# A graph network on one core: VectorE's loop in turns of 14 pairs, and other row numbers in empty slots

### Which function is being tuned?

```python
# each layer: h = max(layernorm(x), 0); x = x + layer(h)
# layers 0, 1, 3: rows of h[src] are scaled, summed by dst, multiplied by W
out = segment_sum(h[src], dst, num_segments=n)
# layer 2: an edge network; its messages are summed by src
e = silu(concat([h[src], h[dst], radial], axis=1) @ We1 + be1)
e = silu(e @ We2 + be2)
e = e * sigmoid(e @ Wa + ba)
agg = segment_sum(e, src, num_segments=n)
```

### What does the change do?

VectorE's loop is unrolled by 14 pairs in place of 7, with 28 starts in one load, and the load stands behind the one-hots of the turn's first step. The empty slots are filled with records whose row number is `1 + 2t + 392p` (t counts 0 to 147 and repeats four times, p is the partition), key -1 and zeros, and ScalarE's Relu on the row numbers becomes a copy.

```diff
--- before.py
+++ after.py
@@ -44,6 +44,7 @@
 
 PAIRS = C // 2
 RING = 7
+TURN = 2 * RING
 CHUNK = 14
 CHUNKS = C // CHUNK
 CW = CHUNK * D
@@ -218,7 +219,8 @@
         strip = part(HALF_PAIRS).bitcast(F16)[:, 0:2 * HALF_PAIRS - 1]
         zeros16 = part(TPAD // 2).bitcast(F16)[:, 0:2 * BSTEP]
         bias_raw, bias_rest, bias_low = (part(BIAS_WIDE)[0:3, :] for _ in range(3))
-        minus = part(SLOTS)
+        filler = part(SLOTS)
+        filler_row = part(SLOTS // 4).bitcast(I32)
         wr_raw, wr_rest, wr_low = (part(D)[0:9 * RQ, :] for _ in range(3))
         wr_sum, wr_term = (part(4 * D)[0:9 * RQ, :] for _ in range(2))
         row_of_i = part(4).bitcast(I32)
@@ -297,7 +299,7 @@
         pad_clear, iota_done, setup_step, degree_rooted = (sem(n) for n in
                                                        ("pad_clear", "iota_done", "setup_step", "degree_rooted"))
         bias_split, rest_made, rows_split = sem("bias_split"), sem("rest_made"), sem("rows_split")
-        zero_ready, filled = sem("zero_ready"), sem("filled")
+        zero_ready, filler_ready, filled = sem("zero_ready"), sem("filler_ready"), sem("filled")
         signed, counts_made, counts_summed, bucket_step, buckets_flipped, group_hot, ranked, placed = (
             sem(n) for n in ("signed", "counts_made", "counts_summed", "bucket_step", "buckets_flipped", "group_hot",
                              "ranked", "placed"))
@@ -453,8 +455,9 @@
             sp.dma_start(xs_by_tile[NODE_REST:P, NODE_TILES, :], zero[0:P - NODE_REST, 0:D]).then_inc(x_copied, 16)
             sp.dma_start(xs_by_tile[:, NODE_TILES + 1, :], zero[:, 0:D]).then_inc(x_copied, 16)
             by_src_rows = by_src.rearrange("(p t) d -> p (t d)", p=P)
+            sp.wait_ge(filler_ready, 1)
             for k in range(4):
-                sp.dma_start(by_src_rows[:, k * SLOTS:(k + 1) * SLOTS], minus).then_inc(filled, 16)
+                sp.dma_start(by_src_rows[:, k * SLOTS:(k + 1) * SLOTS], filler).then_inc(filled, 16)
             sp.wait_ge(x_copied, X_COPIES)
             sp.wait_ge(filled, 16 * 4)
             sp.wait_ge(counts_plus, 1)
@@ -556,6 +559,7 @@
             nc.gpsimd.iota(tmpi[0], [[1, WP]], base=0, channel_multiplier=0)
             nc.gpsimd.iota(e_int[0][:, 0:1], [[0, 1]], base=0, channel_multiplier=1)
             nc.gpsimd.iota(e_int[0][:, 1:2], [[0, 1]], base=DUMP, channel_multiplier=1)
+            nc.gpsimd.iota(filler_row, [[2, SLOTS // 4]], base=1, channel_multiplier=C)
             nc.gpsimd.iota(row_of_i, [[-3, 4]], base=0, channel_multiplier=1)
             nc.gpsimd.memset(epsc[:, :], EPS)
             nc.gpsimd.memset(expo[:, :], -0.5).then_inc(iota_done, 1)
@@ -790,7 +794,7 @@
                     halves = smeta.bitcast(BF16).rearrange("p (t d) -> p t d", d=8)
                     if not (isinstance(q, int) and q < RQ):
                         act.wait_ge(pre_made, q - RQ + 1)
-                    nc.scalar.activation(q_int[slot], by_slot[:, four, 0], ACT.Relu)
+                    nc.scalar.copy(q_int[slot], by_slot[:, four, 0])
                     nc.scalar.copy(q_key[slot], by_slot[:, four, 1])
                     nc.scalar.copy(q_rad[slot].rearrange("p (w a k) -> p w a k", w=3, k=3),
                                    halves[:, four, 4:7].unsqueeze(1).to_broadcast([P, 3, 4, 3])).then_inc(rows_ready, 1)
@@ -852,7 +856,6 @@
             nc.vector.memset(bd_sd[:, :], 0.0)
             nc.vector.memset(ext[:, P:P + 2], 0.0).then_inc(weights_clear, 1)
             nc.vector.memset(ones[:, :], 1.0)
-            nc.vector.memset(minus, -1.0)
             nc.vector.memset(zero[:, :], 0.0).then_inc(zero_ready, 1)
             nc.vector.memset(negbig[:, :], -BIG)
             nc.vector.memset(ones16[:, :], 1.0)
@@ -865,6 +868,10 @@
 
             link = linker(dve, setup_step, 0)
             dve.wait_ge(iota_done, 1)
+            by_record = filler.rearrange("p (t d) -> p t d", d=4)
+            nc.vector.tensor_copy(by_record[:, :, 0], filler_row)
+            nc.vector.memset(by_record[:, :, 1], -1.0)
+            nc.vector.memset(by_record[:, :, 2:4], 0.0).then_inc(filler_ready, 1)
             link(nc.vector.tensor_copy(colf, tmpi[0][:, 0:P]))
             link(nc.vector.tensor_copy(col16[:, :], tmpi[0]))
             link(nc.vector.tensor_copy(pcol[:, :], e_int[0][:, 0:1]))
@@ -1220,22 +1227,27 @@
                         if not (isinstance(g, int) and 2 * g + j == 0):
                             dve.wait_ge(folded, 2 * g + j)
                         at = agg[:, bass.ds(starts[2 * slot + j], WD)]
-                        nc.vector.tensor_tensor(at, at, p_win[third[slot]][:, j * WD:(j + 1) * WD],
+                        nc.vector.tensor_tensor(at, at, p_win[third[slot % RING]][:, j * WD:(j + 1) * WD],
                                                 ALU.add).then_inc(folded, 1)
 
                 def turn_of(t, final=False, l=l):
 
-                    starts = nc.values_load_multi_w_load_instructions(
-                        window[0:1, bass.ds(t * (2 * RING), 2 * RING)], engines=(mybir.EngineType.DVE,), min_val=0,
-                        max_val=(C - WIN) * D,
-                        skip_runtime_bounds_check_because="the set-up keeps every start within 0..(C - WIN) * D")[1]
-                    for s in range(RING):
-                        if not (final and s == RING - 1):
+                    for s in range(TURN):
+                        nxt, at = t * TURN + s + 1, (s + 1) % RING
+                        more = not (final and s == TURN - 1)
+                        if more:
                             if l == L0:
-                                bucket_hots(t * RING + s + 1, (s + 1) % RING)
-                            window_one_hots(t * RING + s + 1, (s + 1) % RING)
-                            split_rows(t * RING + s + 1, (s + 1) % RING, t + (s + 1) // RING)
-                        fold(t * RING + s, s, starts)
+                                bucket_hots(nxt, at)
+                            window_one_hots(nxt, at)
+                        if s == 0:
+                            starts = nc.values_load_multi_w_load_instructions(
+                                window[0:1, bass.ds(t * (2 * TURN), 2 * TURN)], engines=(mybir.EngineType.DVE,),
+                                min_val=0, max_val=(C - WIN) * D,
+                                skip_runtime_bounds_check_because="the set-up keeps every start within 0..(C - WIN) * D"
+                            )[1]
+                        if more:
+                            split_rows(nxt, at, t * (TURN // RING) + (s + 1) // RING)
+                        fold(t * TURN + s, s, starts)
 
                 def stragglers(l=l):
 
@@ -1334,9 +1346,9 @@
                 window_one_hots(0, 0)
                 split_rows(0, 0, 0)
                 turn_of(0)
-                with dve.Fori(1, PAIRS // RING - 1) as t:
+                with dve.Fori(1, PAIRS // TURN - 1) as t:
                     turn_of(t)
-                turn_of(PAIRS // RING - 1, final=True)
+                turn_of(PAIRS // TURN - 1, final=True)
                 dve.wait_ge(folded, 2 * PAIRS * (KEYED[l] + 1))
                 with dve.If(any_missed > 0):
                     stragglers()
```

### What did one profiled run look like?

The page is one execution under the profiler, slowest core; times in us unless marked ns, Lnnn a source line. Parts: engine busy times, 40 slices in busy tenths (PEclk is TensorE's granted clock), DMA queues, the critical chain, the costliest instruction groups (busy, mean ns, idle before and its releaser), DMA issues.

```text
span 3993.5 us, 98552 instructions
## 1 busy us (share of the span) xinstructions
PE 2545.4 (64%) x29974; PEld 1973.2 (49%) x29974; DVE 2816.8 (71%) x7264; ACT 1412.5 (35%) x4558; POOL 2259.0 (57%) x2254
## 2 busy tenths in 40 slices
PE   5760266666564555556666677777776787555558
PEld 3430255555453454555444466666665554455547
DVE  8989887778897677776555456666654466677776
ACT  6982233333232111113333355555543343111102
POOL 0000366666677777777770077777664454777770
PEclk9995688888655555557778799999987899555559
DMA  6004211111343111114443344444468665111119
GB/s 154 0 19 162 88 23 23 24 23 23 110 162 121 25 26 26 26 26 138 154 148 144 150 104 100 99 100 100 96 83 69 115 226 193 26 26 26 26 26 257
DMA packets 320080, 346.40 MB, mean 87 GB/s; under 512 B 160381, under 2 KB 237328, under 8 KB 319888
## 3 DMA queue, kind: packets, MB, share of 16 engines
q1 hardware_dynamic: 248610, 286.43, 22.8%
q0 software_dynamic: 69120, 58.87, 12.1%
q10 hardware_dynamic: 2286, 0.31, 0.0%
HBM read 208.52 MB, written 149.69 MB: 90 GB/s over the span
## 4 chain that ended last, share of the span: by engine, by line
PE 24%; issue 22%; DVE 21%; POOL 13%; DMA 7%; ACT 7%; DVEq 5%; ACTq 1%; SPq 0%; POOLq 0%
POOL arena L595 7%; POOL edges_by_src L585 5%; PE psum L1434 4%; DMA arena<-table,arena 4%; DVE arena L1192 3%; ACT arena L678 3%; DVE aggregate L1223 3%; PE psum L1464 3%; DVEq L1228 3%; PE psum L1556 2%; DVE arena L1200 2%; PE psum L1590 2%; PE psum L1579 2%; PE psum L1498 2%; DVE arena L1209 2%
## 5 line engine op out<-in xcount | busy, mean ns | idle before, releaser
L595 POOL DMA_INDIRECT arena<-table,arena x1176 | 1133.7, 964 | 873.6 <-ACT arena L775 560.0
L1498 PE MATMUL psum<-arena 128*128 128x64 bf16 x14112 | 767.7, 228 | 536.4 <-DVE arena L1212 536.1
L1498 PEld LDWEIGHTS psum<-arena 128*128 128x128 bf16 x14112 | 682.7, 121 | 641.8 <-issue 525.3
L604 POOL DMA_INDIRECT arena<-table_b,arena x592 | 565.1, 955 | 474.5 <-ACT arena L795 304.0
L1223 DVE TENSOR_TENSOR aggregate<-aggregate,psum 128x256 f32 x1176 | 491.3, 418 | 82.8 <-DVE aggregate L1223 6.6
L585 POOL DMA_INDIRECT edges_by_src<-meta,position x392 | 436.0, 1112 | 146.5 <-issue 126.2
L1192 DVE TENSOR_SCALAR arena<-col,arena 128x512 bf16<-128x512 f16 x1176 | 375.4, 361 | 143.9 <-issue 100.3
L774 ACT COPY arena<-src_row 128x2 int32 (+1 forms) x588 | 111.9, 190 | 897.2 <-PE psum L1498 879.1
L782 ACT ACTIVATE arena<-psum,minus_big 128x196 bf16<-128x196 f32 x392 | 162.8, 420 | 353.9 <-PE psum L1527 353.9
L718 ACT ACTIVATE arena<-arena 128x896 f32<-128x896 f32 x112 | 106.4, 950 | 422.1 <-DVE arena L1125 422.1
L1525 PE MATMUL psum<-base_digit,select 98*128 98x196 f16 x784 | 147.9, 290 | 153.1 <-DVE arena L1200 152.6
(11 more groups left out here) (244 smaller groups left out, 5406.5 us busy)
## 6 DMA issues: line engine op xcount, KB each, us to landing
arena<-x_scratch SPq DMA_DIRECT2D x140, 448.0 KB, 4.1
arena<-table_a SPq DMA_DIRECT2D x592, 96.0 KB
x_scratch<-arena SPq DMA_DIRECT2D x84, 448.0 KB, 2.8
table<-aggregate SPq DMA_DIRECT2D x56, 448.0 KB, 2.6
table<-arena SPq DMA_DIRECT2D x56, 448.0 KB, 2.6
arena<-table,arena POOLq DMA_INDIRECT x1176, 2.5
table_a<-arena SPq DMA_DIRECT2D x28, 672.0 KB, 3.2
table_b<-arena SPq DMA_DIRECT2D x28, 448.0 KB, 4.0
```

The lines of the kernel that those rows point to most:

```text
L595: nc.gpsimd.indirect_dma_start(out=e_raw[slot][:, j * D:(j + 1) * D], out_offset=None, in_=table[l][:, :], in_offset=bass.IndirectOffsetOn ...
L604: nc.gpsimd.indirect_dma_start(out=q_b[slot][:, j * D:(j + 1) * D], out_offset=None, in_=table_b[:, :], in_offset=bass.IndirectOffsetOnAxi ...
L1498: last = nc.tensor.matmul(p_win[third[slot]][:, j * WD + b * D:j * WD + (b + 1) * D], e_win[third[slot]][:, j * WP + b * P:j * WP + (b + 1 ...
```

### What were the times without the change?

| | before |
|---|---|
| time, median of 3 runs | 4,012.66 us (3,997.85 to 4,019.09) |
| the profiled execution's own time, and its span | 3,995.37 us, 3,993.5 us |
| TensorE busy | 2,545.4 us, 64% |
| VectorE busy | 2,816.8 us, 71% |
| GpSimd busy | 2,259.0 us, 57% |
| ScalarE busy | 1,412.5 us, 35% |
| gathers of layers 0, 1 and 3 (L595) | 1,176, 964 ns each |
| gathers of layer 2 (L604) | 592, 955 ns each |

### What happened to the run time?

The edit saved 3.5% of the run time.

| | before | after |
|---|---|---|
| time, median of 4 runs each | 4,005.39 us (3,997.85 to 4,019.09) | 3,862.74 us (3,859.73 to 3,866.27) |
| ratio | | 0.9645, 95% interval 0.9623 to 0.9668 |
| profiled execution, and its span | 3,995.37 us, 3,993.5 us | 3,859.73 us, 3,857.9 us |

The account below looks back on a forecast made before the run. GpSimd was taken to pace the third layer where undisturbed, with one-row reads slowing its end, and VectorE to bound the first. Savings of 65 + 5 + 30 - 1, about 99 us off 4,012.66, gave 3,914 us, range 3,870 to 3,958.

Parts of the forecast that it names:

- the partly filled tiles of the third layer: Third layer, earlier in the stage: different rows in partly empty tiles may give 5 to 10 us; 5 in the sum.
- the first layer: VectorE's loop: 14 of 28 turns go at 2.6 us, 36 us; 30 us net, the load partly covered by one-hots.
- empty slots that all read one row: Third layer: Relu turns -1 into row 0, all lanes read one 256-byte row, and late gathers slow to 1.9 us.
- The late quads: Third layer's end: 98 late gathers at 1.25 to 1.31 us, 123 to 128 us in place of 190, 62 to 67 less.
- The other layers: Second and fourth layers: nothing expected; in the second, GpSimd runs at 1.28 us and a seven-slot ring hides VectorE's pause.
- The feared side: Doubled loop body refetches instructions, 42 turns lose 3 us each, the gather stays slow: 4,040 us; chance of slower 0.03.
- the set-up: Set-up: three small added VectorE instructions cost about 1 us.

### Why was the prediction right in kind and too small?

The forecast was 3,914 us, the kernel took 3,862.74. Two terms of the sum were mis-sized: the partly filled tiles of the third layer, put at 5 us and measured at 21.9, and the first layer, put at 30 us and measured at 49.2. Both mechanisms were as forecast. Of the 135.6 us that the span lost, the third layer gave 81.0 and the first 49.2.

**The main cause: empty slots that all read one row.** The forecast said that the empty slots of the third layer's order, all turned into row 0, slow its gathers, and that other rows would free them. That holds: with the filled slots alone the kernel takes 3,911.19 us, ratio 0.9795, and the third layer's stage 770.7 us, from its first gather to the first copy of the fourth layer, against 851.0 before and 770.0 with the whole change. It is the row that is shared, not row 0: with row 20,001 in every empty slot the stage took 861.3 us. It is the lanes of a gather that must differ: with 128 rows that were the same in all tiles the stage took 769.8 us, with one row per tile 813.7.

**The late quads were sized well.** Different rows were to bring 62 to 67 us in the late, wholly empty tiles, where gathers would run at 1.25 to 1.31 us. The 103 gathers there went from 190.2 to 131.3 us, 58.9 less, at 1.27 us each; VectorE's wait for their rows fell from 77.0 us to 23.4.

**The partly filled quads were undersized.** The step said that "partly empty tiles may give 5 to 10 more". They gave 21.9 us: the first 489 gathers went from 647.7 to 625.8 us. Only half of the empty slots are in the tail (103 tiles, 13,184 slots); the others are spread over the earlier tiles (12,592). With rows that differed between tiles and not within one, the earlier quads, of four tiles each, took 5.39 us, against 5.31 before and 5.13 after: sharing within a gather is enough to lose all of it. The forecast took the pace there, 1.31 us a gather at 0.45 of DMA share, for the undisturbed one; it held a cost of 3%. By which wait the shared rows cost that is open: VectorE's wait for gathered rows hardly moved there (111.5 us before, 108.5 after).

**The first layer was undersized.** The step said that VectorE stands still for 2.6 us at the head of each turn of its loop, for a register load of 2.25 us in the median, that 14 of 28 turns go, that a load of 28 values may take longer than one of 14, and that 30 us is the net. With the longer turns alone the kernel takes 3,950.25 us, ratio 0.9888, and the first layer, from its first gather to the first scatter, went from 584.3 to 535.3 us, 49 less. These two figures lie between two kinds: loads of 14 values took 1.32 us and 3.18 in turn. A load of 28 takes 1.85 us every time, so it did grow over the quick one that began at the same place, but no slow one is left. VectorE's idle at the heads fell from 72.1 us to 30.0 with half the heads and the load still in front, and to 19.3 with the load behind the one-hots, where it runs while VectorE works off 1.2 us of them. Half the heads thus saved 42.1 us of idle time, where 36 had been reckoned and 30 left as the net, and the place of the load 10.7. By one run with the load in front, 33.6 of the 49 us came from the fewer heads and 15.6 from the place of the load; some 5 of the 15.6 are VectorE's instructions, which took longer in that run, and that is not explained. The Trainium skill, page "Runtime: NRT & Kernel Launch", section "Instruction fetch mechanics", puts a register load at some 200 ns for each register even in bulk. Here 28 values from on-chip memory in 1.85 us are 66 ns each, and the loads of 14 came to 94 and 227 ns each, so no one figure per register fits this load.

**The other layers.** No gain was forecast for the second and fourth layers, since GpSimd's gathers at 1.28 us set their pace. The stretch from the first scatter to the third layer and the fourth layer gave 2.8 and 2.6 us; all eight kernels that were measured, changed there or not, lie within 2.9 and 5.0 us of one another in these stretches, so this is not clear of their scatter.

**The feared side did not come.** A doubled loop body was to cost 3 us a turn in fetched instructions. With the longer turns alone nothing of it shows: VectorE's idle at a head fell to 1.4 us, and the queues that bring instructions moved 70 packets in the whole execution against 64 before, 6 more for 42 turns.

**The sum.** 99 us were forecast; the spans differ by 135.6. The terms were off by -6 (late quads), +17 (earlier quads, against 5), +19 (first layer), +5 (the other layers), and +1 for the set-up, whose 1 us did not show: 36 in all, the difference. The other 14 us or so of the miss lie in the base: the sum was taken from 4,012.66 us, the median of before when the forecast was made, which came to 4,005.39 with one more run, while the profiled executions took 3,995.37 and 3,859.73.

### What carries over to other kernels?

Padding that an indirect DMA still reads wants a different row in each lane: one shared dummy row makes the padding the dearest part of the gather, here 7.5 us for four gathers that did no work against 5.1 us, and where a fifth of the lanes were padding, the gathers that did work were slower by 3%. Look for it where the DMA share rises while the GB/s fall. In an unrolled loop, a register load at the head stops the engine each turn: load more values at once, and put the load behind work that is already free to run. Look at the single loads and not at their median: here they were of two kinds.

### What did the runs show of the hardware?

Many lanes that read one row in device memory were slow. With one row for all empty slots, 512 reads (four gathers) took 7.49 us (row 0) and 7.33 us (row 20,001), 14.3 to 14.6 ns a read of 256 bytes, with VectorE waiting for the gathered rows all through (77.0 us in 25 waits over the 103 wholly empty tiles, before); with 128 rows per gather they took 5.1 us, at GpSimd's pace. At 14.5 ns the 128 reads of one gather come to 1.86 us (worked out), over GpSimd's 1.25 us between gathers. With one row per tile, another in the next tile, four gathers took 5.58 us, so reads of different rows seem to overlap. Queueing at one row fits all of these runs, but which part of the memory path queues was not tried. The Trainium skill, page "DMA: Bandwidth & Descriptors", section "Latency and other measured facts", gives the latency of HBM as 0.2 us on average and 2 us at high load. That is not the same quantity as a packet's time, but the gathers' packets here went from 0.09 us with different rows to 0.64 us on one row, and the slow ones at the lower load, 64 against 95 GB/s: in this kernel the addresses, not the load, made the difference.

The register load of 14 values took 1.32 and 3.18 us in strict turn, 42 times each, and left gaps of 1.67 and 3.53 us; that of 28 values took 1.85 us in all 42 cases, in front of the one-hots or behind them, so its length does not hang on its place in the turn. The slow loads begin 14 values, 56 bytes, behind the quick ones in the table, and those of 28 values begin where the quick ones did. That the place in the table decides fits all of these loads; no run tried it.
